# First attention: ScalarE instead of GpSimd scales the gated heads

## What was changed

ScalarE scales `z` in place with four copies of 128 columns, each with its own head's column of `inverse_rms` as the scale. In groups 1 to 7 it does so after its copy of the turned queries and ahead of its next high parts; the last group's `z` is scaled between the high parts and the store of `xv` 0. GpSimd keeps the power. TensorE's `turn_z` now waits for ScalarE.

```diff
+        def scale_z(g):
+            act.wait_ge(pool_rms, g + 1)
+            act.wait_ge(dve_z, g + 1)
+            for h in range(HPG):
+                cols = slice(h * P, (h + 1) * P)
+                scaled = act.activation(z[:, cols], z[:, cols], ACT.Copy, scale=inverse_rms[:, h:h + 1])
+            scaled.then_inc(act_z, 1)
@@ ScalarE, loop over groups
             gate_tanh(g)
             store_q_turned(g)
+            if g >= 1:
+                scale_z(g - 1)
             high_due(position + 2)
@@ ScalarE, behind the loop
         store("xk", 0)
         high_due(position + 1)
+        scale_z(NG - 1)
         store("xv", 0)
@@ GpSimd
-        def normalise_z(g):
+        def invert_rms(g):
             pool.wait_ge(act_mean, g + 1)
-            pool.wait_ge(*((pool_z, g) if g else (pool_const, 3)))
+            pool.wait_ge(*((act_z, g) if g else (pool_const, 3)))
             pool.tensor_tensor(inverse_rms[:, :], mean_square[:, :], minus_half[:, :], ALU.pow).then_inc(pool_rms, 1)
-            pool.wait_ge(pool_rms, g + 1)
-            pool.wait_ge(dve_z, g + 1)
-            pool.tensor_tensor(heads(z[:, :]), heads(z[:, :]), per_head(inverse_rms[:, :]), ALU.mult).then_inc(pool_z, 1)
@@ TensorE
         def turn_z(g):
-            pe.wait_ge(pool_z, g + 1)
+            pe.wait_ge(act_z, g + 1)
```

More of the change, by code:

```diff
@@ L212, in build @@
         sem(s) for s in ("act_tanh", "dve_gate", "pe_decay", "act_decay", "pe_score", "dve_prob", "pe_y"))
-    act_square, act_mean, pool_rms, dve_z, pool_z, pe_tz, act_zt, dve_zt = (
-        sem(s) for s in ("act_square", "act_mean", "pool_rms", "dve_z", "pool_z", "pe_tz", "act_zt", "dve_zt"))
+    act_square, act_mean, pool_rms, dve_z, act_z, pe_tz, act_zt, dve_zt = (
+        sem(s) for s in ("act_square", "act_mean", "pool_rms", "dve_z", "act_z", "pe_tz", "act_zt", "dve_zt"))
     act_ctx, dve_ctx, bar_ready, h_added = sem("act_ctx"), sem("dve_ctx"), sem("bar_ready"), sem("h_added")
@@ L973, in _ @@
             if g >= 1:
-                normalise_z(g - 1)
-        normalise_z(NG - 1)
+                invert_rms(g - 1)
+        invert_rms(NG - 1)
         pool.wait_ge(bar_ready, 1)
```

## What the kernel has to compute

```python
x = x + _L0_attn_ref(_layernorm(x), Wq, Wk, Wv, Wo, Wg, Win, dt_bias, A_log_bias, gnorm_w)
x = x + _L0_xattn_ref(_layernorm(x), ctx_4096, mask, ...)
x = x + _L0_ffn_ref(_layernorm(x), ...)

# in _L0_attn_ref, y is (B, L, heads, 128)
rms = jnp.sqrt(jnp.mean(jnp.square(y), axis=-1, keepdims=True) + RMS_EPS)
y = y / rms * gnorm_w
gate = (hidden_states @ Wg.T).reshape(B, L, H, D)
y = y * (gate * jax.nn.sigmoid(gate))
return y.reshape(B, L, H * D) @ Wo.T
```

## Where the time went without the edit

| What | Before |
|---|---|
| time, median of 3 runs | 298.13 us (297.9 to 298.36) |
| the profiled execution's own time | 298.39 us |
| span of its slowest core | 296.6 us |
| PE busy | 280.9 us (95%) |
| DVE busy | 271.4 us (91%) |
| ACT busy | 237.5 us (80%) |
| POOL busy | 51.9 us (17%) |
| GpSimd's multiply of `z`, L950 | 8 times, 1076 to 1262 ns |
| GpSimd's power, L947 | 8 times, mean 1880 ns |

### One profiled run, no edit

The page is one execution under the profiler, slowest core; times in us unless marked ns, Lnnn a source line. Parts: engine busy times, 40 slices in busy tenths (PEclk is TensorE's granted clock), DMA queues, the critical chain, the costliest instruction groups (busy, mean ns, idle before and its releaser), DMA issues.

```text
span 296.6 us, 4254 instructions; the slowest of 8 cores (294.0 to 296.6 us)
## 1 busy us (share of the span) xinstructions
PE 280.9 (95%) x1403; PEld 223.0 (75%) x1411; DVE 271.4 (91%) x414; ACT 237.5 (80%) x446; POOL 51.9 (17%) x44
## 2 busy tenths in 40 slices
PE   6778899999999999999899999999999998989996
PEld 2456677777777878777688888888888876768885
DVE  2489799999999999998999989989999998999992
ACT  3389699779779788995999998987987786867840
POOL 1041016415235145050002101101101000000000
PEclk9979799999999999999999999999999999999999
DMA  6999999999969888989889999999987963899101
GB/s 156 275 352 338 348 328 345 333 341 323 325 233 283 257 299 281 284 302 296 313 233 303 335 344 336 350 348 317 305 291 272 301 225 133 276 296 323 66 0 35
DMA packets 13414, 82.30 MB, mean 277 GB/s; under 512 B 1744, under 2 KB 2256, under 8 KB 3920
## 3 DMA queue, kind: packets, MB, share of 16 engines
q1 hardware_dynamic: 13392, 82.03, 83.9%
HBM read 81.76 MB, written 0.26 MB: 277 GB/s over the span
## 4 chain that ended last, share of the span: by engine, by line
PE 61%; DVE 27%; DMA 4%; issue 3%; ACT 3%; SPq 1%; DVEq 0%; ACTq 0%
DVE w_low L593 17%; PE ps_proj L120 11%; PE ps_proj L122 11%; PE ps_proj L121 10%; PE ps_out L120 5%; PE ps_out L121 5%; PE ps_out L122 5%; PE ps_turn L1069 4%; DMA raw<-in_v 4%; PE ps_score L1169 2%; PE ps_y L1180 2%; PE ps_y L1129 2%; ACT w_high L316 2%; PE ps_side L1069 1%; PE ps_score L1119 1%
## 5 line engine op out<-in xcount | busy, mean ns | idle before, releaser
L593 DVE TENSOR_TENSOR w_low<-raw,w_high 128x1024 fp32r<-128x1024 f32 x150 | 191.0, 1316 | 8.3 <-ACT w_high L316 8.1
L316 ACT ACTIVATE w_high<-raw 128x1024 fp32r<-128x1024 f32 x150 | 149.6, 1062 | 10.8 <-DMA raw<-in_k 3.6
L120 PE MATMUL ps_proj<-w_high,xt_high 128*128 128x512 f32 x152 | 67.1, 441 | 5.6 <-DVE w_low L593 3.3
L122 PE MATMUL ps_proj<-w_high,xt_low 128*128 128x512 f32 x152 | 61.3, 403 | 0.0
L121 PE MATMUL ps_proj<-w_low,xt_high 128*128 128x512 f32 x152 | 61.3, 403 | 0.0
L120 PEld LDWEIGHTS ps_proj<-w_high,xt_high 128*128 128x128 f32 x152 | 29.6, 195 | 16.0 <-DVE w_low L593 6.3
L122 PEld LDWEIGHTS ps_proj<-w_high,xt_low 128*128 128x128 f32 x152 | 29.7, 195 | 6.9
L121 PEld LDWEIGHTS ps_proj<-w_low,xt_high 128*128 128x128 f32 x152 | 29.7, 195 | 6.8 <-issue 1.7
L120 PE MATMUL ps_out<-w_high,left_high 128*128 128x512 f32 x76 | 32.3, 425 | 1.3 <-DVE left_low L753 0.9
L121 PE MATMUL ps_out<-w_low,left_high 128*128 128x512 f32 x76 | 30.1, 395 | 0.0
L122 PE MATMUL ps_out<-w_high,left_low 128*128 128x512 f32 x76 | 30.0, 395 | 0.0
(11 more groups left out here) (196 smaller groups left out, 412.4 us busy)
## 6 DMA issues: line engine op xcount, KB each, us to landing
raw<-in_gu SPq DMA_DIRECT2D x10, 1024.0 KB, 5.7
raw<-in_q SPq DMA_DIRECT2D x8, 1024.0 KB, 14.7
raw<-in_gate SPq DMA_DIRECT2D x8, 1024.0 KB, 13.7
raw<-in_o SPq DMA_DIRECT2D x8, 1024.0 KB, 8.2
raw<-in_xk SPq DMA_DIRECT2D x8, 1024.0 KB, 6.5
raw<-in_xv SPq DMA_DIRECT2D x8, 1024.0 KB, 7.2
raw<-in_xq SPq DMA_DIRECT2D x8, 1024.0 KB, 8.3
raw<-in_xo SPq DMA_DIRECT2D x8, 1024.0 KB, 7.4
```

The costliest lines, as they stand in the source:

```text
L120: pe.matmul(out, lh, rh, start=first, stop=False)
L122: return pe.matmul(out, ll, rh, start=False, stop=last)
L316: act.activation(w_high[:, c % SPLIT, half(h), :], raw[:, c % RAW, half(h), :], ACT.Copy).then_inc(act_high, 1)
L593: dve.tensor_tensor(w_low[:, c % SPLIT, half(h), :], raw[:, c % RAW, half(h), :], w_high[:, c % SPLIT, half(h), :].bitcast(F32), ALU.subtr ...
```

## On the chip

New time over old: 1.0053, so slower.

The kernel with the change took 299.83 us in the median of its four runs, the kernel before 298.01 us beside it. Times in this document are medians of all runs of a kernel, while the ratios leave out slow runs, in which some cores show a lower granted clock, such as the one of 312.1 us here (the other three have a median of 299.65 us). The ratio is 1.0053, with a 95% interval of 1.0039 to 1.0067: the change makes the kernel slower by about 1.6 us (1.2 to 2.0 us).

A forecast was written before the change was run, and what follows sets the result against it. VectorE was taken to set the first attention's pace by a small margin, with TensorE close behind. Sum: 298.1 - 2.0 (lighter VectorE) + 1.0 (late ScalarE) = 297.1 us, range 295.2 to 298.9 us.

The forecast's parts named there:

- 2.0 us won up to the last group: First attention: VectorE's lighter groups gain about 2.0 us, not eight times 0.85 us, as TensorE follows until its wait is used up.
- 1.0 us lost at its end: End of first attention: last heads' high part ends near 133.5 us, VectorE took it up at 132.46 us; about 1.0 us lost.
- VectorE is freed by 0.85 us per group: Each group: without GpSimd's 1.08 us multiply, VectorE's subtraction beside it falls from 2059 to 1208 ns, 0.85 us shorter.
- priced at 1.1 us from the four exponentials: Each group: ScalarE's four added short activations, priced like the four exponentials, take about 1.1 us.
- The 2.4 us: First attention: TensorE waits for VectorE only ahead of the value products, 2.4 us over six groups.
- ScalarE's idle time of 1.7 us: Middle groups: ScalarE's idle time of about 1.7 us ahead of the turned heads absorbs the added scaling.
- The rival given in the prediction: TensorE at its floor in middle groups: 0.6 us won back, late ScalarE chain costs 2.0 us, 299.5 us; slower's chance 0.24.

## Review

### Why the prediction was wrong

The prediction was 297.1 us, a gain of 1.0 us made of 2.0 us won up to the last group and 1.0 us lost at its end. The kernel took 299.83 us, 1.6 us more than before by the ratio of 1.0053. Below, "the stretch" runs from VectorE's first gated product `z` to its addition of the first attention's output: 93.27 us before, 94.46 us with the change. A step is the time from the high part of one group's heads to that of the next.

**The main cause of the slowdown** is ScalarE's time for the last two scalings, with no gain ahead of them to pay for it. With only these two on ScalarE and the other six on GpSimd as before, the kernel was slower by 0.38% (0.24 to 0.53%), and the stretch grew by 1.05 us of the change's 1.19 us. The scaling delays the high part of the heads by 0.87 us in the last group and by another 1.16 us behind it, and 0.95 us of that comes back in VectorE's work behind it. It is ScalarE's time and not the new way of `z`: with the same copies made on a tile that nobody reads afterwards, and GpSimd still multiplying `z`, the same steps grew by the same amounts and the kernel took 300.02 us.

The six scalings ahead add only 0.10 us to the stretch, as a sum of a gain and a loss. With those of groups 0, 1, 4 and 5 on ScalarE and the other four on GpSimd, the stretch was 1.16 us shorter than before; with those of groups 2 and 3 on ScalarE as well it was 1.26 us longer again. By these numbers the two are as dear as the last two: without them the six would have gained about what the last two lose.

**That VectorE is freed by 0.85 us per group: right.** In a middle group the subtraction that had stood beside GpSimd's multiply of `z` fell from 2059 ns to about 1.21 us, and VectorE was busy for 6.3 us less in the whole kernel, near the 6.8 us that eight times 0.85 us make.

**That ScalarE loses 1.0 us at the end: right.** The two late steps grew by 2.03 us, the passage behind them, up to the addition of the first attention's output, shrank by 0.95 us, which leaves 1.08 us. The scaling was priced at 1.1 us from the four exponentials. It is drawn with 1.27 to 1.30 us and pushes what follows by 1.17 us. The Trainium skill, page "ScalarE: Activation LUTs", section "What ACT_TABLE_LOAD costs", gives 186 ns plus 0.833 ns per column for an activation and about 93 ns more for a scale read from a column; for 128 columns that is an estimate of 386 ns. The trace agrees: the shortest of the 32 copies took 386 ns, though their median is 422 ns.

**That 2.0 us are won up to the last group: this is the step that failed.** Measured from VectorE's first gated product to the high part of the sixth group's heads, the change loses 0.13 us (-0.29, -0.22, +0.52 and +0.12 us in the first four steps, nothing in the next two). Two things went wrong in it.

First, the waits were misread. The 2.4 us were the idle time of PEld, the weight loads, and a load may be late without a matmul being late. The row for the matmuls themselves had 0.6 us in two waits:

```profile
PE ps_y L1129 <- DVE prob L670: 0.6, 2, 0.3
```

In four middle groups VectorE had no gap, at 11.43 us from one `z` to the next (11.46 us from one high part to the next), but TensorE's own work took just as long: its matmuls were busy for 11.36 us of the 11.43 us before, and with the multiply left out the steps stayed at 11.45 us with TensorE busy for all of it, while VectorE was 0.85 us lighter and began to wait. The two engines were level, and freeing one of them bought nothing.

Second, the groups where something was to be had are those with extra work, and there ScalarE's added time took it back. With the multiply left out, 0.56 us came off the group in which the context is split and 0.26 us off the one with the router weights. With the change the first rose by 0.52 us instead. Counted from the heads' high part ahead of it, ScalarE's context copy started 7.70 us later before and 8.87 us later after the change, while VectorE was ready for it 7.58 us after the same point instead of 9.05 us; so VectorE waited 1.97 us for it. That ScalarE's idle time of 1.7 us absorbs the scaling was true at the point where the idle time lay, ahead of the turned heads, and false for the work between the scaling and that point. With the scalings of groups 2, 3, 6 and 7 left to GpSimd, the kernel took 297.09 us against 298.20 us, a ratio of 0.9965 (0.9952 to 0.9978), and the two steps fell from 12.53 and 11.83 us to 11.45 and 11.63 us.

That the forecast of 297.1 us is the time of this kernel with half of the change is chance: it has neither the 2.0 us of gain nor the 1.0 us of loss of the forecast. The rival given in the prediction, waits that are won back by 0.6 us and a late chain that costs its full 2.0 us, had the right side, nearly the right time (299.5 us) and the right reason, TensorE at its floor in the middle groups, but the shares were otherwise: no net gain ahead, and about half of the late 2.0 us.

What stays open: the stretch shows 1.2 us, the times 1.6 us (1.2 to 2.0 us). Behind the stretch both kernels take the same (158.98 and 159.00 us). Whether the rest lies ahead of it is not shown: there the cores of one profile differ by up to 2.7 us. Open as well is a part of the 0.24% (0.10 to 0.37%) by which the kernel was slower with groups 0 to 5 on ScalarE: 0.33 us of it lie behind the last matmul, and the full change does not have them.

### What to carry to other kernels

Idle time of an engine can take new work only if everything between the new work and the idle gap may come later. Look up who waits for each item of the list in between, above all in the groups that carry extra items (a table load, a one-time split) and in the last one. And when one engine has no gap, ask for the other's own work per round before counting the gain: here 11.43 us stood against 11.45 us. A wait of TensorE is to be read from the matmuls' row, not from the weight loads' row.

### What the runs showed of the hardware that was not expected

GpSimd's power over 4 columns is drawn for 2.0 us and reads SBUF like the multiply, yet a subtraction that began inside it kept its 1212 ns, and with the change one that began inside a power drawn for 1.02 us took 1215 ns. The multiply over 512 columns, drawn for 1.08 us, lengthened the subtraction beside it by 0.85 us. Another multiply of this size, GpSimd's of `tok_q`, lengthened a subtraction that began 0.19 us before its end by only 0.06 us, to 1273 ns. In these traces the drawn length of a GpSimd instruction says little about what it costs VectorE; which instruction it is, and how much of it is left when the subtraction begins, says more.
